# Five products for two columns in a second of six chained convolutions, with the work around it placed anew

**Trace summary.** One profiled execution on the slowest core, in us unless ns is written; L12 is line 12 of the kernel. 1 busy time (PEld: TensorE's weight loads), 2 busy tenths in 40 slices (PEclk: granted clock), 3 DMA queues, 4 the chain that ended last, 5 costly groups with the idle time before them and its releaser, 6 DMA issues.

```text
span 544.6 us, 23807 instructions; the slowest of 8 cores (540.7 to 544.6 us)
## 1 busy us (share of the span) xinstructions
PE 526.0 (97%) x10816; PEld 369.4 (68%) x10816; DVE 289.2 (53%) x332; ACT 299.0 (55%) x356; POOL 393.7 (72%) x356
## 2 busy tenths in 40 slices
PE   7988899999999999999999999999999999999994
PEld 2343368788888677777777777777777776777551
DVE  0164756557455465645546564454656446664322
ACT  1464456664565656556565655656565565557461
POOL 0357698997778788777888877788877777785630
PEclk9998999999999999999999999999999999999998
DMA  7994533322333332233333322333411111111233
GB/s 226 259 255 112 161 104 91 116 79 82 92 108 119 99 126 94 74 87 120 118 101 120 97 79 81 120 119 91 125 64 41 42 62 41 41 60 61 63 98 117
DMA packets 16372, 56.41 MB, mean 104 GB/s; under 512 B 2224, under 2 KB 2992, under 8 KB 16272
## 3 DMA queue, kind: packets, MB, share of 16 engines
q1 hardware_dynamic: 15984, 54.69, 32.7%
q10 hardware_dynamic: 288, 0.20, 0.2%
HBM read 36.73 MB, written 18.16 MB: 101 GB/s over the span
## 4 chain that ended last, share of the span: by engine, by line
PE 84%; ACT 1%; POOL 0%; DVE 0%; issue 0%; DVEq 0%; ACTq 0%; POOLq 0%
PE ps L337 79%; PE ps L274 5%; ACT hidden L418 1%; POOL far L368 0%; ACT near L447 0%; ACT far L454 0%; DVE near L538 0%; DVE far L538 0%; DVEq L113 0%; ACTq L113 0%; POOLq L366 0%; POOLq L363 0%
## 5 line engine op out<-in xcount | busy, mean ns | idle before, releaser
L337 PE MATMUL ps<-near,w 64*32 64x512 f32 (+1 forms) x4864 | 496.9, 545 | 0.0
L337 PE MATMUL ps<-far,w 64*32 64x512 f32 (+1 forms) x4864 | 485.0, 545 | 8.3 <-POOL far L368 6.1
L368 POOL COPY far<-near 32x1028 f32<-32x1028 f32 x310 | 358.0, 1155 | 130.3 <-ACT near L447 53.3
L337 PEld LDWEIGHTS ps<-far,w 64*32 64x32 f32 x4864 | 197.0, 106 | 86.0 <-issue 16.0
L337 PEld LDWEIGHTS ps<-near,w 64*32 64x32 f32 x4864 | 211.6, 106 | 61.5 <-issue 12.6
L538 DVE SCALAR_TENSOR_TENSOR near<-ps,small_sb,far 128x512 f32<-128x512 f32 x128 | 94.4, 792 | 146.0 <-PE ps L337 146.0
L447 ACT ACTIVATE near<-ps,small_sb 128x1024 f32<-128x1024 f32 x64 | 71.3, 1114 | 108.2 <-PE ps L337 108.2
L538 DVE SCALAR_TENSOR_TENSOR far<-ps,final_bias,far 128x512 f32<-128x512 f32 x64 | 48.5, 816 | 74.2 <-PE ps L337 74.2
L418 ACT ACTIVATE hidden<-large_sb,small_sb 128x512 f32<-128x512 f32 (+40 forms) x128 | 74.0, 653 | 2.0 <-PE ps L274 2.0
L454 ACT ACTIVATE far<-ps,small_sb 128x1024 f32<-128x1024 f32 x64 | 70.8, 1107 | 0.0
L439 ACT ACTIVATE near<-near 128x1024 f32<-128x1024 f32 x32 | 33.8, 1058 | 52.2 <-DVE near L514 52.2
(11 more groups left out here) (25 smaller groups left out, 25.1 us busy)
## 6 DMA issues: line engine op xcount, KB each, us to landing
near<-x SPq DMA_DIRECT2D x32, 514.0 KB, 5.4
far<-x SPq DMA_DIRECT2D x32, 514.0 KB, 4.3
out<-far SPq DMA_DIRECT2D x32, 514.0 KB, 5.0
far<-kept SPq DMA_DIRECT2D x10, 128.5 KB, 2.5
w<-weights SPq DMA_DIRECT2D x5, 192.0 KB, 10.2
kept<-near SPq DMA_DIRECT2D x14, 64.2 KB, 3.7
large_sb<-large SPq DMA_DIRECT2D x1, 527.0 KB, 9.4
kept<-near SPq DMA_DIRECT2D x3, 128.5 KB, 2.2
```

The source lines that it names most:

```text
L337: mm = pe.matmul(tile, w_sb[c][half(h), i, t, end, :], src[half(h), f // 2, first:first + count], start=start and L < CONVS, stop=stop)
L368: nc.gpsimd.tensor_copy(out=far(L, k)[q, :, :], in_=near(L, k + 1)[q, :, :]).then_inc(next_in[L][k % FAR[L]], 16)
```

**Timings so far.**

| | before |
|---|---|
| time, median of 3 | 546.85 us |
| profiled execution, slowest core (span) | 544.6 us |
| TensorE matmul busy | 526.0 us (97%) |
| TensorE weight load busy | 369.4 us (68%) |
| VectorE busy | 289.2 us (53%) |
| ScalarE busy | 299.0 us (55%) |
| GpSimd busy | 393.7 us (72%) |
| chain that ended last: TensorE | 84% |
| DMA | 56.41 MB, 104 GB/s |
| VectorE sum of neighbouring columns (128x512), mean | 1494 ns x32 |
| VectorE addition of the shared product, mean | 1292 ns x32 |
| VectorE far copy, mean | 884 ns x64 |
| ScalarE copy of a level, mean | 1062 ns x32 |

**Reference program.**

```python
def conv_ref(x, w1, b1, w2, b2):          # used three times in a row
    out = relu(conv3x3_same(x, w1) + b1)
    return conv3x3_same(out, w2) + b2 + x

x = conv_ref(x, L0...); x = conv_ref(x, L1...); x = conv_ref(x, L2...)
nd = log(|c * rel| + 1) / (log(|c * pos| + 1) + EPS)   # rel: lower triangle of i - j
h = relu(nd[..., None] * W1 + b1)                      # 32 hidden values a pixel
return x + einsum('qkm,mh->qkh', h, W2) + b2
```

**Patch.** Convolution 4 gets the form of convolution 2 (`SHARED`). Its input, level 4, is laid out with even and odd columns apart, and near and far column sums are made for it. The near sums of both such convolutions are made by `tensor_reduce` on VectorE instead of `tensor_tensor`. The far copies of level 4 move from VectorE to ScalarE. The first three far slots of x are no longer loaded: VectorE, GpSimd and ScalarE copy them from the near ones. In the first 16 jobs ScalarE makes one of the two quad copies that GpSimd made. Slots, lags and the order of the first loads are changed too, and a scratch buffer of the runtime is set to 1024 bytes.

```diff
@@ -41,18 +22,26 @@
 PLANE = COLS // 2
 TILES = 4
 
-SHARED = (2,)
+SHARED = (2, 4)
+
+COPIED = 3
+
+FILLING = 16
 
 TURNED = (0, 0, 1, 1, 0, 0, 1)
-NEAR = (3, 3, 2, 3, 3, 3)
-FAR = (5, 3, 6, 2, 5, 3)
+NEAR = (4, 3, 2, 3, 3, 3)
+FAR = (5, 3, 4, 3, 8, 3)
 SUMS = 3
 PAIR_SUMS = 2
-NEAR_SUMS = {2: 3}
-
-
-LAG = (4.0, 3.5, 4.0, 2.0, 4.0)
-X_LAG = 1.0
+NEAR_SUMS = {2: 2, 4: 3}
+
+REDUCE = True
+
+ACT_FAR = (4,)
+
+
+LAG = (4.0, 2.25, 3.5, 4.0, 3.75)
+X_LAG = 1.3
 
 
 def order():
@@ -71,6 +60,8 @@
                 continue
             if c == 0 and k >= done[1] + FAR[0]:
                 continue
+            if L in SHARED and (k >= done[L] + NEAR_SUMS[L] or k > done[L] + PAIR_SUMS):
+                continue
             ready = ended[c - 1, min(k + 1, STEPS - 1)] + LAG[c - 1] if c else X_LAG * k
             if best is None or (max(ready, now), -c) < best[:2]:
                 best = (max(ready, now), -c, c, k)
@@ -83,6 +74,8 @@
 
 
 JOBS = order()
+
+TURN = {job: n for n, job in enumerate(JOBS)}
 
 
 SHARED_TURNS = {job: n for n, job in enumerate(job for job in JOBS if job[0] in SHARED)}
@@ -230,11 +223,14 @@
                     sp.dma_start(dst[1, :, 0, :], src[low, 1, :]).then_inc(kept_in[L], 16)
                     sp.dma_start(dst[1, :, 1, :], src[low, 0, :]).then_inc(kept_in[L], 16)
 
-            for k in range(3):
+            for k in range(COPIED + 1):
                 load_near(k)
-                load_far(k)
+            load_far(COPIED)
             load_weights(1)
-            load_far(3)
+            for k in range(COPIED + 1, NEAR[0]):
+                load_near(k)
+            load_far(COPIED + 1)
+            load_weights(2)
             sp.wait_ge(padded, 1)
             for c, k in JOBS:
                 L = c + 1
@@ -242,10 +238,10 @@
                     sp.wait_ge(conv_done[0], k + 1)
                     load_near(k + NEAR[0])
 
-                if c == 0 and k == 0:
-                    load_far(4)
-                elif c == 0 and k < 3:
-                    load_weights(k + 1)
+                if c == 0 and COPIED + 2 + k < FAR[0]:
+                    load_far(COPIED + 2 + k)
+                if c == 1 and k < 1:
+                    load_weights(3)
                 elif c == 1 and k == 1:
                     sp.dma_start(large_sb[:, :], large).then_inc(large_in, 16)
                 elif c == 1 and 2 <= k < 4:
@@ -364,7 +360,7 @@
                 if sums_before is not None:
 
                     pool.wait_ge(*sums_before)
-                for q in (quad(TURNED[L]), quad(2 + TURNED[L])):
+                for q in (quad(TURNED[L]), quad(2 + TURNED[L]))[:1 if TURN[L - 1, k + 1] < FILLING else 2]:
                     nc.gpsimd.tensor_copy(out=far(L, k)[q, :, :], in_=near(L, k + 1)[q, :, :]).then_inc(
                         next_in[L][k % FAR[L]], 16)
 
@@ -376,6 +372,12 @@
                 if k >= PAIR_SUMS:
                     pool.wait_ge(conv_done[L], k - PAIR_SUMS + 1)
                 pair_sums(L, far(L, k), far_sums[L][:, k % PAIR_SUMS, :, :]).then_inc(far_sums_made[L], 1)
+
+            def first_far(k):
+
+                pool.wait_ge(x_near_in[k + 1], 16)
+                q = quad(TURNED[0])
+                nc.gpsimd.tensor_copy(out=far(0, k)[q, :, :], in_=near(0, k + 1)[q, :, :]).then_inc(x_far_in[k], 4)
 
             for L in range(CONVS):
                 at = slice(PLANE, WIDTH, PLANE + 1) if L in SHARED else slice(0, WIDTH, WIDTH - 1)
@@ -385,6 +387,8 @@
             last.then_inc(padded, 1)
             pool.wait_ge(padded, 1)
             quads_before = sums_before = None
+            for k in range(COPIED):
+                first_far(k)
             for c, k in JOBS:
                 L = c + 1
                 if L < CONVS and k > 0:
@@ -454,15 +458,41 @@
                     nc.scalar.activation(far(L, k)[:, :, 1:COLS + 1], sums(j), ACT.Relu,
                                          bias=bias_sb[:, c:c + 1]).then_inc(far_made[L], 1)
 
+            def hand_on(L, k):
+
+                act.wait_ge(far_made[L], k + 1)
+                act.wait_ge(near_made[L], k + 2)
+                q = quad(2 + TURNED[L])
+                nc.scalar.activation(far(L, k)[q, :, :], near(L, k + 1)[q, :, :], ACT.Copy).then_inc(next_in[L][k % FAR[L]], 16)
+
+            def first_far(k):
+
+                act.wait_ge(x_near_in[k + 1], 16)
+                q = quad(2 + TURNED[0])
+                nc.scalar.activation(far(0, k)[q, :, :], near(0, k + 1)[q, :, :], ACT.Copy).then_inc(x_far_in[k], 4)
+
             act.dma_start(w_sb[0][:, 0:3, :, :, :], weights[:, 0]).then_inc(weights_in[0], 16)
             act.dma_start(small_sb[:, :], small).then_inc(small_in, 16)
             act.wait_ge(zeros_made, 1)
             nc.scalar.activation(magnitude[:, 3:4], hidden[:, 0, 0:1], ACT.Ln, bias=1.0)
             act.wait_ge(small_in, 16)
             act.wait_ge(padded, 1)
+            for k in range(COPIED):
+                first_far(k)
             for j, (c, k) in enumerate(JOBS):
                 if c % 2 == 0:
                     relu_level(j, c, k)
+                if c + 1 in ACT_FAR:
+                    L = c + 1
+                    if k >= FAR[L]:
+                        act.wait_ge(conv_done[L], k - FAR[L] + 1)
+                        act.wait_ge(near_made[L + 2], k - FAR[L] + 1)
+                        if L == 4:
+                            act.wait_ge(out_stored[k % FAR[4]], 16 * (k // FAR[4]))
+                    act.wait_ge(near_made[L], k + 1)
+                    nc.scalar.activation(far(L, k)[:, :, 0:WIDTH - 1], near(L, k)[:, :, 0:WIDTH - 1], ACT.Copy).then_inc(far_made[L], 1)
+                if c + 1 < CONVS and k > 0 and j < FILLING:
+                    hand_on(c + 1, k - 1)
                 if c == 2 and k == 0:
                     prepare()
                 if c == 4 and k == 0:
@@ -547,20 +577,32 @@
                         if L == 4:
                             dve.wait_ge(out_stored[k % FAR[4]], 16 * (k // FAR[4]))
                     dve.wait_ge(near_made[L], k + 1)
-
-                    nc.vector.tensor_copy(out=far(L, k)[:, :, 0:WIDTH - 1],
-                                          in_=near(L, k)[:, :, 0:WIDTH - 1]).then_inc(far_made[L], 1)
+                    if L not in ACT_FAR:
+                        nc.vector.tensor_copy(out=far(L, k)[:, :, 0:WIDTH - 1],
+                                              in_=near(L, k)[:, :, 0:WIDTH - 1]).then_inc(far_made[L], 1)
                     if L in SHARED:
                         if k >= NEAR_SUMS[L]:
                             dve.wait_ge(conv_done[L], k - NEAR_SUMS[L] + 1)
                         both = by_parity(L, near(L, k))
-                        nc.vector.tensor_tensor(near_sums[L][:, k % NEAR_SUMS[L], :, :], both[:, :, 0, :],
-                                                both[:, :, 1, :], ALU.add).then_inc(near_sums_made[L], 1)
+                        sum_pairs(near_sums[L][:, k % NEAR_SUMS[L], :, :], both).then_inc(near_sums_made[L], 1)
+
+            def sum_pairs(to, src):
+                if REDUCE:
+                    return nc.vector.tensor_reduce(to, src.rearrange("p s o n -> p s n o"), mybir.AxisListType.X, ALU.add)
+                return nc.vector.tensor_tensor(to, src[:, :, 0, :], src[:, :, 1, :], ALU.add)
+
+            def first_far(k):
+
+                dve.wait_ge(x_near_in[k], 16)
+                for q in (quad(1 - TURNED[0]), quad(3 - TURNED[0])):
+                    nc.vector.tensor_copy(out=far(0, k)[q, :, :], in_=near(0, k)[q, :, :]).then_inc(x_far_in[k], 4)
 
             nc.vector.memset(hidden[:, 0, :], 0.0).then_inc(zeros_made, 1)
             dve.wait_ge(small_in, 16)
             nc.vector.tensor_tensor(final_bias[:, :], bias_sb[:, 5:6], out_bias, ALU.add).then_inc(final_bias_made, 1)
             dve.wait_ge(padded, 1)
+            for k in range(COPIED):
+                first_far(k)
             dve.wait_ge(final_bias_made, 1)
             for j, (c, k) in enumerate(JOBS):
                 if c % 2:
@@ -653,7 +695,7 @@
     }
     shared = {name: np.ascontiguousarray(v) for name, v in shared.items()}
     in_maps = [{"x": tiled(a["x"][n]), **shared} for n in range(CORES)]
-    nc = bacc.Bacc("TRN2", target_bir_lowering=False, num_devices=1)
+    nc = bacc.Bacc("TRN2", target_bir_lowering=False, num_devices=1, dynamic_dma_scratch_size=1024)
     aps = {name: nc.dram_tensor(name, v.shape, mybir.dt.from_np(v.dtype), kind="ExternalInput").ap()
            for name, v in in_maps[0].items()}
     out = nc.dram_tensor("out", (STEPS, P, 2, WIDTH), F32, kind="ExternalOutput").ap()
```

**Predicted.** TensorE, busy all the time in the steady stretch, was taken to bound the kernel: 546.9 - 13.7 = 533.1 us, less 2 us gained in the filling, gave 531 us, 8 times in 10 between 526.5 and 537.5 us.

**Outcome.** Change in run time: -1.5%.

The changed kernel takes 540.09 us (median of 4 runs, 538.63 to 540.82) against 547.61 us for the kernel before on the same chip: a ratio of 0.985, 95% interval 0.9827 to 0.9872. It is faster by 7.5 us, about half of what was forecast, and 540.09 lies above the range. Two runs in which one die stood at a lower clock (one of 564.06 us with the quad copies on two engines, one of 587.62 us of the kernel before on the same chip) are left out of all comparisons. The profiled execution's span is 536.8 us (544.6 before).

A forecast was written before the change was run, and what follows sets the result against it.

The forecast's parts named there:

- The work taken away: Convolution 4's matmuls on TensorE: 0.43 us saved in each of 32 steps, 13.7 us, all on the path.
- The others keep up, both stay near 70%: Steady stretch: each matmul removed shortens the run if other engines keep up; VectorE and ScalarE stay near 70%, TensorE nearly full.
- The filling gains 2 us: Start of the run: ScalarE makes half the quad copies for 16 jobs, 1.5 MB less is loaded; 2 us gain.
- the 6.1 us of waits for GpSimd's quad copies: TensorE's waits for GpSimd's quad copies over the whole run, 6.1 us, claimed to lie mostly in the filling.
- 1.5 MB less traffic against one copy more: Filling: 1.5 MB less is loaded, while the first convolution waits for one copy more; part of the 2 us gain.
- GpSimd at 89% as the way to a slower kernel: In-order GpSimd can't hide latency; 0.6 us wait in each of 32 rounds costs 19 us, ends at 550; slower 7%.

**Why the prediction missed.**

The forecast was 531 us, the result 540.1 us. Of the 9 us between them 6.5 us are in the drain, which the forecast did not price, and 2.7 us in the filling.

**The work taken away: right.** The forecast took 0.43 us from each of 32 steps of convolution 4, 13.7 us. The start times of all matmuls give 508.1 us of work before and 494.4 us after, and between 100 and 400 us TensorE stays busy for all of the time. The change is faster for this reason.

**"The others keep up, both stay near 70%": the step that failed.** It was read from the steady stretch, where VectorE and ScalarE are indeed at 67 to 70% and GpSimd at 86% (89% forecast), and was carried over to the whole run. In the drain, the last twenty of 192 jobs, it didn't hold. In the last eight of them only convolutions 4 and 5 are left, and their work sits on ScalarE: with five products for two columns a round there is reading the shared product (0.67 us), 1.5 us of standing still for VectorE's addition, the ReLU (1.06 us), the copy (1.06 us) and the hidden rows of the position term (2.46 us), 6.64 us in all, against 5.6 us of matmuls. With the plain form the round was 6.01 us and TensorE set it. The main cause of the smaller gain is this in-order queue of ScalarE in the drain: TensorE lost 10.9 us over its work in the last twenty jobs instead of 4.4 us.

The runs bear it out. With convolution 4 alone made plain again TensorE lost 4.2 us there, and 5.3 us of this difference of 6.7 us lie in the last eight jobs, behind steps 30 and 31 of convolution 4 and 29 and 30 of convolution 5. With the copy moved into the standing-still stretch the round fell to 5.59 us and the loss to 9.2 us. With the hidden rows of the last four steps left out the loss fell to 6.0 us and the time from 539.6 to 533.7 us. With the two quad copies of the last steps made side by side, which shortens the chain from convolution 4 into convolution 5 by 0.63 us, the losses stayed and the kernel took 539.1 us.

TensorE's last long wait for hidden rows takes 2.9 to 3.0 us. Behind it TensorE's granted clock fell from 2.4 to 1.2 GHz for 3.4 us on six of the eight cores, and the last but one job lost 1.6 to 1.7 us there, against 0.4 us on the other two, whose wait was as long. On core 5 the clock is 0.76 on average between 521 and 528 us:

```profile
521.00:528.00 7.00, 5.41 (x72) 1.79 (x80) 0.13 (x1) 3.95 (x7) 0.33 (x1) 0.76 0.32 113
```

The Trainium skill says in "PSUM — Partial Sum Buffer", section "Engine vs sequencer instructions", that the queues of ScalarE, VectorE and GpSimd are strictly first in, first out. The trace agrees: on core 3 the hidden rows could have started at 513.9 us, when TensorE had read the old ones, but stand in the queue behind a wait for VectorE until 514.8 us, the ReLU and the copy, and start at 516.8 us.

Leaving out the hidden rows helps more than it explains: the kernel before also waited there (1.9 us behind step 29 of convolution 5). The run with the plain form is the one that puts 6.7 us on the form itself. A second buffer for the hidden rows, which would let ScalarE make them a step ahead, was not run.

**Left open in the drain.** Of the 10.9 us, 1.6 us comes from two steps of convolution 2 in a row, which need the same PSUM banks for the shared product; it is there with a plain convolution 4 too (2.0 us) and not before, so it belongs to the new order. Another 1.7 us, behind step 26 of convolution 5 and step 28 of convolution 4, is there only with the new form; TensorE's records name GpSimd's quad copies for 0.7 us of it, and no run took it apart.

**"The filling gains 2 us": missed by 2.7 us.** It lost 23.9 us against 23.2. With convolution 4 plain it lost 21.2 us, so the new order, lags and shared hand-ons do bring the 2 us, and the new form takes 2.7 us back, of it 0.9 and 1.2 us behind step 3 of convolutions 2 and 3. (The total is sure to about 1.4 us only, the difference between 22.7 and 24.1 us in two runs whose filling was the same.) Nor did the 6.1 us of waits for GpSimd's quad copies lie mostly in the filling: on core 0 of the kernel before 2.7 us of them came in the drain. The copies instead of the first loads, for which the forecast counted 1.5 MB less traffic against one copy more, bring next to nothing: with the loads put back the filling lost 24.2 us and the kernel took 539.8 us. Their price was more than a copy: VectorE's began only at 11.3 us on core 0, behind the small constants and a 1.00 us addition, and the first convolution got going at 13.5 instead of 10.4 us, on that core at half clock up to about 19 us.

**GpSimd at 89% as the way to a slower kernel: didn't come.** It was busy for 86.3% of the time between 100 and 200 us and TensorE had no idle time there. Its quad copies became shorter, 1073 ns instead of 1155 ns on the mean, which the forecast did not count.

**What to carry to other kernels.**

When matmuls are taken from a pipeline, look at each stage of it by itself: the steady stretch, the filling and the drain run different mixes of work, and the engine that has room on average can be the one that sets the pace where only two stages are left. On an in-order queue count the waits too: an instruction that waits for another engine belongs behind work that is ready. A short load saved at the start is worth only what the next wait leaves of it.

**What the runs showed of the hardware.**

VectorE's sum of neighbouring columns, 512 outputs from 1024 values, took 1.52 us as TENSOR_TENSOR in the steady stretch, but 0.69 us when GpSimd stood still; as TENSOR_REDUCE it took 1.26 us. From the kernel before, core 0, VectorE's timeline at the start and its group between 200 and 300 us, and then the changed kernel's group between 200 and 300 us, core 5:

```profile
25.02 0.69 DVE L557 TENSOR_TENSOR near_sums<-near 128x512 f32<-128x512 f32 x1
```

```profile
L557 DVE TENSOR_TENSOR near_sums<-near 128x512 f32<-128x512 f32 x6 | 9.1, 1519 | 0.0
```

```profile
L591 DVE TENSOR_REDUCE near_sums<-near 128x512 f32<-128x1024 f32 x13 | 16.3, 1255 | 1.6 <-DVE near L568 1.6
```

GpSimd's quad copy took 1156 ns with the first and 1072 ns with the second form between 100 and 460 us, and 1.03 to 1.04 us beside an idle VectorE. The Trainium skill says in "SBUF — State Buffer", section "SBUF: two separate sides", that VectorE, in an operation with two SBUF inputs, and GpSimd take one port pair in turns, each holding it for its whole instruction. The durations of the sum agree: 0.69 us alone, 1.52 us beside copies of 1.16 us. The reduction doesn't take part in it: it took 1.25 us beside an idle GpSimd (the first one on each of the eight cores) and 1.26 us beside a busy one (504 of them), and the 353 quad copies beside which VectorE did only reductions took 1.04 us, where the 184 beside only the TENSOR_TENSOR sum took 1.39 us. VectorE's own copies do take part: a quad copy beside one in the run with the copies on two engines took 1.50 us. The Trainium skill also calls `tensor_reduce` the slowest operation of VectorE ("VectorE: DVE Perf Modes", section "Rules for kernel authors"). Beside an idle GpSimd it was the slower of the two forms here (1.25 against 0.69 us). Beside GpSimd's copies it was the faster of the two forms, 1.26 against 1.52 us, and the measurement decides.

TensorE's clock fell after one wait of 4.4 us at the start on core 0 (from 9.1 to 13.5 us, matmuls of 1.08 us a group in place of 0.63 us) and did not after a wait of 3.6 us on core 3. Two of the eight cores kept the full clock between 8 and 20 us in the changed kernel, one in its repeat, none in the run with the plain convolution 4, and four in the run without the late hidden rows. In that run the filling lost 20.3 to 21.9 us on the four cores that kept the clock and 23.5 to 25.5 us on the others, which is why it lost less on the mean.
